# A macaron stack on one core: local attention with scores ahead of the turning and values by head, first attention with its chunks behind the turning

## The diff under test

In the local attention the scores of run u+3 are issued ahead of the turning of run u. The values matmul of a pair becomes one matmul for each head: 64 value columns against that head's 64 query columns, to that head's half of the partitions. Both runs of a tile write columns of one PSUM bank, and a single ScalarE copy of 128 x 512 takes the tile; VectorE's copy is gone. In the first attention the chunk is made right behind the turning, and both halves of the values of the unit before come in the odd step.

```diff
--- before.py
+++ after.py
@@ -671,11 +671,12 @@
         if s + 2 < STEPS0:
             scores(s + 2)
         turn(s)
-        if u:
-            values(u - 1, j)
         c = s % (BATCH * KTILES)
         if pair + 1 < PAIRS0 and c < CHUNKS0:
             make(pair + 1, c)
+        if u and j % 2:
+            values(u - 1, j - 1)
+            values(u - 1, j)
     for j in range(KTILES):
         values(STEPS0 // KTILES - 1, j)
     for g in range(GROUPS):
@@ -2177,18 +2178,18 @@
             if half == 0:
                 way = t % SHIFTED
                 pe.wait_ge(k.sem(f"lf_early{way}"), 32 * (ll * len(range(way, TILES, SHIFTED)) + t // SHIFTED + 1))
-            if u >= 2:
-                pe.wait_ge(k.sem("lf_out_copied"), unit + u - 1)
-                pe.wait_ge(k.sem("lf_out_low"), unit + u - 1)
+                if t >= 2:
+                    pe.wait_ge(k.sem("lf_out_copied"), tile + t - 1)
             keys = b["v"][:, t + 1, :] if half else b["shifted"][:, t % SHIFTED, :]
             for c in range(PAIRS):
-                o = pe.matmul(k.ps[:, 4 + half, c * P:(c + 1) * P], keys[:, c * P:(c + 1) * P], b["pT"][:, half, c, :],
-                              start=True, stop=True)
+                for h in range(2):
+                    o = pe.matmul(k.ps[h * HDL:(h + 1) * HDL, 4 + t % 2, c * P + half * WINDOW:c * P + (half + 1) * WINDOW],
+                                  keys[:, (2 * c + h) * HDL:(2 * c + h + 1) * HDL],
+                                  b["pT"][:, half, c, h * WINDOW:(h + 1) * WINDOW], start=True, stop=True)
             o.then_inc(k.sem("lf_values"), 1)
 
         def project_out(t):
-            pe.wait_ge(k.sem("lf_out_copied"), unit + 2 * t + 2)
-            pe.wait_ge(k.sem("lf_out_low"), unit + 2 * t + 2)
+            pe.wait_ge(k.sem("lf_out_copied"), tile + t + 1)
             if t:
                 pe.wait_ge(k.sem("lf_added"), tile + t)
             for c in range(PAIRS):
@@ -2199,9 +2200,9 @@
         for u in range(DEEP):
             scores(u)
         for u in range(RUNS):
-            turn_probs(u)
             if u + DEEP < RUNS:
                 scores(u + DEEP)
+            turn_probs(u)
             if u:
                 values(u - 1)
             if u % 2 and u > 1:
@@ -2311,26 +2312,22 @@
             a.activation(b["pT"][:, u % 2, :, :].rearrange("p c r -> p (c r)"), k.ps[:, 2 + u % 2, :], ACT.Copy)\
                 .then_inc(k.sem(COPIED[0]), 1)
 
-        def out_copy(u):
-            t, half = divmod(u, 2)
-            a.wait_ge(k.sem("lf_values"), unit + u + 1)
+        def out_copy(t):
+            a.wait_ge(k.sem("lf_values"), unit + 2 * t + 2)
             if t >= 2:
                 a.wait_ge(k.sem("lf_out_projected"), tile + t - 1)
-            to, src = (x.rearrange("p (c r) -> p c r", c=PAIRS) for x in (b["oT"][0:HDL, t % 2, :], k.ps[0:HDL, 4 + half, :]))
-            a.activation(to[:, :, half * WINDOW:(half + 1) * WINDOW], src[:, :, 0:WINDOW], ACT.Copy)\
-                .then_inc(k.sem("lf_out_copied"), 1)
+            a.activation(b["oT"][:, t % 2, :], k.ps[:, 4 + t % 2, :], ACT.Copy).then_inc(k.sem("lf_out_copied"), 1)
 
         exps(0)
         exps(1)
         for u in range(RUNS):
-            if u > 1:
-                out_copy(u - 2)
+            if u % 2 and u > 1:
+                out_copy(u // 2 - 1)
             if u + 2 < RUNS:
                 exps(u + 2)
             if u % 2 == 0:
                 copy(u)
-        out_copy(RUNS - 2)
-        out_copy(RUNS - 1)
+        out_copy(TILES - 1)
 
         for i in range(2):
             a.wait_ge(k.sem("lf_shifted"), 2 * ll + i + 1)
@@ -2451,14 +2448,6 @@
             v.tensor_copy(b["pT"][:, u % 2, :, :].rearrange("p c r -> p (c r)"), k.ps[:, 2 + u % 2, :])\
                 .then_inc(k.sem(COPIED[1]), 1)
 
-        def out_copy(u):
-            t, half = divmod(u, 2)
-            v.wait_ge(k.sem("lf_values"), unit + u + 1)
-            if t >= 2:
-                v.wait_ge(k.sem("lf_out_projected"), tile + t - 1)
-            to, src = (x.rearrange("p (c r) -> p c r", c=PAIRS) for x in (b["oT"][HDL:P, t % 2, :], k.ps[HDL:P, 4 + half, :]))
-            v.tensor_copy(to[:, :, half * WINDOW:(half + 1) * WINDOW], src[:, :, WINDOW:P]).then_inc(k.sem("lf_out_low"), 1)
-
         def add(t):
             v.wait_ge(k.sem("lf_out_projected"), tile + t + 1)
             v.tensor_tensor(b["y"][:, t, :], k.ps[:, OUT_HOME, 0:P], b["y"][:, t, :], ALU.add).then_inc(k.sem("lf_added"), 1)
```

## The program it belongs to

```python
# first attention: 16 heads of 64, batch 4, 512 tokens
p = softmax(q @ k.T / 8); att = p @ v; x = x + xn + gelu(att) @ w_post   # xn: x normed, the input of q, k, v

# local attention: 8 heads of 64, windows of 64 queries,
# keys are the window before and the own one (128 keys)
q, k = xpos(l2norm(q) * qs), xpos(l2norm(k) * ks)
sim = einsum('bhwid,bhwjd->bhwij', q * 8, k)      # 64 x 128 per head and window
sim = where((i < j) | (i > j + 64) | (j == -1), -max, sim)
out = einsum('bhwij,bhwjd->bhwid', softmax(sim), v)
x = x + out @ wo
```

## The kernel as it stood

| what | before |
|---|---|
| time, median of 3 | 3970.22 us (3959.37 to 3976.15) |
| profiled execution, its time and span | 3961.28 us, span 3959.5 us |
| TensorE, VectorE, ScalarE busy, share of the span | 77%, 56%, 39% |
| chain that ended last, by engine | PE 60%, DVE 21% |
| first attention, 172 to 660 us: TensorE busy, clock | 485.59 of 488 us, 1.00 |
| one pass of local attention, 1935 to 2075 us: TensorE, VectorE, ScalarE busy, clock | 106.24, 84.07, 73.87 of 140 us, 0.98 |
| idle time of VectorE before L2435, waiting for L2162 (whole span) | 198.4 us |
| idle time of TensorE before L2171, waiting for L2445 (whole span) | 116.0 us |

### Its profile

One profiled execution on the slowest core, in us unless ns is written; L12 is line 12 of the kernel. 1 busy time (PEld: TensorE's weight loads), 2 busy tenths in 40 slices (PEclk: granted clock), 3 DMA queues, 4 the chain that ended last, 5 costly groups with the idle time before them and its releaser, 6 DMA issues.

```text
span 3959.5 us, 53435 instructions
## 1 busy us (share of the span) xinstructions
PE 3036.1 (77%) x17760; PEld 1907.7 (48%) x17760; DVE 2231.6 (56%) x6100; ACT 1538.6 (39%) x3901; POOL 267.3 (7%) x416
## 2 busy tenths in 40 slices
PE   4699999557777769997778776463639289899699
PEld 4444445535645644444565564461439234444344
DVE  1376765257658655766766764237424455566545
ACT  2466666235535523554544552111102012355222
POOL 2100000110000000000000000321030300111000
PEclk7899999789989988998999997787759589899699
DMA  4200000430100100001010011451027135000044
GB/s 147 90 1 1 1 1 1 130 93 6 31 26 4 33 16 0 1 1 35 12 25 26 12 25 57 151 151 54 25 77 216 28 82 122 11 1 1 4 103 111
DMA packets 98560, 189.39 MB, mean 48 GB/s; under 512 B 14976, under 2 KB 61184, under 8 KB 93696
## 3 DMA queue, kind: packets, MB, share of 16 engines
q1 hardware_dynamic: 89824, 168.76, 15.4%
q0 software_dynamic: 7424, 16.86, 1.4%
q10 hardware_dynamic: 1056, 0.52, 0.0%
HBM read 148.53 MB, written 20.53 MB: 43 GB/s over the span
## 4 chain that ended last, share of the span: by engine, by line
PE 60%; DVE 21%; issue 4%; POOL 4%; DMA 4%; ACT 3%; DVEq 2%; SPq 0%; POOLq 0%; ACTq 0%
PE ps L1588 6%; PE ps L936 5%; PE ps L1331 4%; PE ps L633 3%; PE ps L645 3%; PE ps L950 3%; PE ps L2162 3%; PE ps L658 3%; PE ps L964 3%; PE ps L1599 3%; DVE arena L2435 2%; POOL slots_in L333 2%; POOL arena L339 2%; PE ps L2230 2%; DVE arena L2445 2%
## 5 line engine op out<-in xcount | busy, mean ns | idle before, releaser
L950 PE MATMUL ps<-arena 32*128 32x512 f32 (+3 forms) x1024 | 330.3, 586 | 9.9 <-ACT arena L1068 9.7
L936 PE MATMUL ps<-arena 32*128 32x512 f32 (+3 forms) x1024 | 328.4, 595 | 10.0 <-DVE arena L1119 4.8
L1068 ACT ACTIVATE arena<-ps 128x512 f32<-128x512 f32 (+3 forms) x384 | 199.2, 549 | 275.8 <-DVE ps L1155 139.1
L1588 PE MATMUL ps<-xT,arena 128*128 128x512 f32 x544 | 257.9, 598 | 1.4 <-ACT arena L233 1.4
L2435 DVE CUSTOM_DVE_ANT_0 arena<-ps,arena 128x128 f32<-128x128 f32 x512 | 118.1, 287 | 198.7 <-PE ps L2162 198.4
L763 DVE TENSOR_REDUCE arena<-ps 128x2 f32<-128x1024 f32 x128 | 156.8, 1225 | 124.8 <-PE ps L633 124.5
L2137 PE MATMUL ps<-ident,arena 128*128 128x128 f32 x1024 | 144.3, 299 | 87.5 <-DVE arena L2419 82.4
L2303 ACT ACTIVATE arena<-arena 128x128 f32<-128x128 f32 x512 | 197.5, 388 | 5.0 <-DVE arena L2435 5.0
L936 PEld LDWEIGHTS ps<-arena 32*128 32x128 f32 x1024 | 146.6, 198 | 106.6 <-DVE arena L1122 61.3
L2137 PEld LDWEIGHTS ps<-ident,arena 128*128 128x128 f32 x1024 | 131.6, 208 | 134.0 <-DVE arena L2419 133.8
L2127 PE MATMUL ps<-arena,xT 128*128 128x512 f32 x384 | 179.1, 607 | 10.4 <-DMA arena<-in_lf_scales 7.7
(11 more groups left out here) (303 smaller groups left out, 6540.9 us busy)
## 6 DMA issues: line engine op xcount, KB each, us to landing
arena<-in_l_w SPq DMA_DIRECT2D x80, 512.0 KB, 4.2
arena<-gates_dram SPq DMA_DIRECT2D x64, 512.0 KB, 6.6
arena<-in_l_w SPq DMA_DIRECT2D x48, 514.0 KB, 4.6
arena<-arena SPq DMA_DIRECT2D x128, 128.0 KB, 2.3
arena<-slots_in SPq DMA_DIRECT2D x32, 256.0 KB, 3.0
arena<-in_l_w SPq DMA_DIRECT2D x34, 192.0 KB, 2.4
slots_out<-arena SPq DMA_DIRECT2D x20, 260.0 KB, 5.6
slots_in<-arena POOLq DMA_DIRECT2D x16, 256.0 KB, 10.9
```

The costliest lines, as they stand in the source:

```text
L936: pe.matmul(k.ps[:, MAX_BANKS[mm % len(MAX_BANKS)], 0:cols], b["q"][group(j), g, bt * SEQ + t * P:bt * SEQ + (t + 1) * P], b["k"][group(j) ...
L950: o = pe.matmul(k.ps[:, bank, first:SEQ], b["k"][group(j), g, bt * SEQ + t * P:bt * SEQ + (t + 1) * P], b["q2"][group(j), it % 2, first:SE ...
L1068: a.activation(to[:, first:SEQ], k.ps[:, bank, first:SEQ], ACT.Exp).then_inc(k.sem("fa_exp"), 1)
L1588: o = pe.matmul(k.ps[:, 4 + 2 * (step % 2) + half, :], weights(step)[:, half * P:(half + 1) * P], k.xT[:, g * GROUP:(g + 1) * GROUP], star ...
```

## Forecast, written ahead of the run

The prediction took TensorE's own work to bound the local attention once its waits were filled: 110 us less there, 11 us more in the first attention, about 98 us less in sum, so 3872 us, range 3845 to 3912.

## Measured

Change in run time: -4.4%.

The kernel after takes 3790.57 us (median of 4 runs, 3788.53 to 3792.34), the kernel before 3967.38 us (4 runs). The ratio is 0.9555 with a 95% interval of 0.9536 to 0.9573, so 177 us or 4.5% less. Forecast were 3872 us and 98 us less.

A forecast was written before the change was run, and what follows sets the result against it.

The forecast's parts named there:

- the order of the scores in the local attention: Local attention: scores of run u+3 put into TensorE's wait for norming; a pair 8.15 to about 6.3 us, 110 us less.
- TensorE's own work: Local attention: what binds after the change, 6.2 us per pair of runs from turning, scores, values and projection.
- the forecast's 4.7: Local attention: VectorE's work in a pair of runs, about 4.7 us, below TensorE's 6.2.
- 0.1 us of reserve: Local attention: 0.1 us left over on top of 6.2 us, giving a pair of about 6.3 us.
- The narrow values matmuls bring no gain and no loss: Local attention values: twice as many matmuls with half the columns, counted as no loss and no gain.
- wrong sign: First attention: new order removes nothing as TensorE is 99.5% busy, and a wait makes it 11 us longer.
- a wait in the steps without a chunk: First attention, even steps: 2.07 us of work against 2.6 us until normed; 0.5 us on 22 steps, 11 us more.
- four pairs that the forecast left out: Local attention: the forecast multiplied 1.85 us by some 60 pairs in four passes.
- strongest way to a slower kernel: Local attention: narrow values matmuls cost 0.145 us each, a pair 8.9 us, kernel about 4025 us; slower overall given 0.03.

## Looking back

### Why the prediction was wrong: the main cause held, its size and two smaller steps did not

The forecast was 98 us less, 3872 us with a range of 3845 to 3912; measured were 177 us less, 3790.57 us.

**The main cause is the order of the scores in the local attention.** There the work goes in runs of 64 queries: scores, maxima, exponentials, norming, turning (the transposition of the probabilities), values; two runs make a pair. With the scores of run u+3 ahead of the turning of run u as the only edit, the kernel took 3819.92 us beside 3968.07 us of before: 148 of the 177 us. TensorE used to stand until VectorE had normed the probabilities, and VectorE then stood until TensorE had made the scores. The forecast named this mechanism, and its claim that TensorE's own work is what binds afterwards also held: a pair of runs went from 8.15 to 5.89 us with no wait left in it. VectorE had 4.2 us of work in a pair of the kernel after (21.1 of 27.9 us busy), less than the forecast's 4.7, and didn't bind.

**The step that failed there is the size of TensorE's own work.** The forecast put 110 us for this edit (1.85 us times 60 pairs); it was 2.26 us times 64 pairs, 145 us. It had summed 6.2 us from the groups of the old order and added 0.1 us of reserve; the work took 5.89 us. A turning takes 0.49 us from start to start and not 0.58, and the values ahead of the projection 0.89 and not 0.99. A group behind or ahead of one of another shape (the rows and columns of the array that its matmuls use) takes longer, and turning, values and projection here all have 128*128. But a pair has four changes of shape in the old order and four with the scores ahead, so their number isn't what shrank. The single starts in the traces show what the old groups held besides: the second matmul of a turning starts 165 ns behind the first both behind a wait and behind a change of shape, where the later ones follow at 109 ns, and in the old order the turnings stood behind a wait and the values behind the scores. With the scores ahead a change stands before the turning, where the wait was, and none before the values. This reading rests on the rows; no run isolated it.

**"The narrow values matmuls bring no gain and no loss" was wrong, but by less than their own shortening.** The edit makes one matmul for each head of 64 value columns by 64 queries, where a pair of heads had one of 128 by 128. A run's values fell from 0.99 to 0.62 us. 0.27 us of this is that two neighbouring matmuls that write different halves of the partitions overlap: with the same matmuls in an order in which most neighbours use the same half, they took 0.89 us and the kernel 30.5 us more. The forecast inferred their cost from the scores, 16 instructions in 1.09 us; but those stream 128 columns and these 64. What the edit brings in the end is 5.89 to 5.58 us a pair, 0.31 us or about 20 us in all (the four passes went from 391.3 us with the scores ahead alone to 370.5 us with both), less than the 0.65 us that the two runs' values give: now turning and values no longer share a shape, and the turning takes 0.59 us again and the projection 1.09. That part hangs on the new order: with the values by head alone the kernel took 3968.12 us, as before, as TensorE's waits grew by what the values saved (1.11 and 0.62 us to 1.58 and 0.90).

**The first attention was forecast with the wrong sign.** Its steps hold scores, a turning, values and, in 84 of 128 steps, a chunk of the next pair of heads' queries, keys or values. The forecast argued that a TensorE busy for 99.5% of the stage leaves a new order nothing to remove, and added 11 us for a wait in the steps without a chunk. The wait came (0.45 us before the norming's result, 6.58 us for two steps and not 6.18; 0.40 times the 22 such pairs of steps is 9 us). But the stage got 13.3 us shorter. The failing step is to take the busy share for a floor: a group that reads as busy from end to end still got shorter by its place alone. With only the chunk moved behind the turning, the stage was 15.5 us shorter and the kernel took 3954.85 us beside 3968.07; each of the 84 steps with a chunk got 0.18 us shorter. Turning and chunk use the array in one shape, and TensorE changes shape three times in such a step and no longer four. That it is the shape, and not some other trait of the neighbour, is borne out in the local attention: a turning between scores and values takes 0.49 us while the values have its shape, and 0.59 us with the narrow ones. Making both halves of a unit's values in the odd of two steps, the stage's other edit, then cost 2.3 us net.

The Trainium skill, "TensorEngine Tiling (Array Packing)", section "Key Properties", says that a change of the tiling mode drains TensorE and that different tiles can run in parallel. The times agree with both: about 0.18 us for a change that falls away, and 0.62 against 0.89 us for the same values matmuls with and without neighbours in different tiles.

The sum closes within what the runs scatter: from 98 us, 35 more for the order of the scores (about 26 for the shorter pair, the rest for four pairs that the forecast left out), 20 for the values and 24 for the sign of the first attention (from 11 more to 13 less) make 177 us.

**The forecast's strongest way to a slower kernel** had each narrow matmul instruction cost as much as a wide one, 0.145 us. Over a whole group of 16, the changes of shape at its ends included, an instruction took 38 ns, and 56 without the overlap.

### What to carry to other kernels

When two engines wait for each other in turn, look for work of the one that needs nothing from the other at that point and issue it ahead of the wait; shortening work that lies outside that round gives nothing until the round is broken. Once an engine binds, its floor is no sum of the groups of the old order: read groups from start to start, look what stands ahead of and behind each (a wait, a change of the array's shape), and count the changes, since a busy TensorE can still gain by having groups of one shape stand together. Small matmuls pay most when neighbours use different halves of the array: here the order of the heads alone was worth 30.5 us.

### What the runs showed of the hardware

- A change of shape costs about 0.18 us of TensorE (15.5 us over 84 steps), and the profile shows it as busy time, not as a wait: about half of it lengthens the group ahead, half the group behind (turning 1.02 to 0.93 us, chunk 1.06 to 0.96). Its sign in the timeline is a weight load that starts no earlier than its group, with "issue" before it (0.17 us behind a turning, 0.76 or more behind matmuls of 512 columns); with one shape on both sides the chunk's weight load started at 383.43, ahead of its matmul at 383.54.
- Narrow matmuls (128 rows, 64 columns of weights, 64 streamed, float32): within a group an instruction starts every 29 ns in the mean with halves in turn, every 58 ns in the same half; the 128 x 128 ones with 128 streamed columns start every 112 ns.
- The idle column understates a wait of TensorE: 1.11 us was worth 1.28, and 0.62 was worth 0.69 (the projection took 1.68 us to the start of the next turning, 0.99 us to the next group with the scores ahead alone). The column starts at the end shown for the group ahead, 1.16 us behind its start for the values and 1.06 for the projection, and the next group can start 0.99 us behind it.
- The clock had a small part. Each pass of the local attention in the kernel before began with two waits of TensorE of about 2 us. In the fourth pass (they end at 2239.16 and 2243.25) the granted clock fell behind the first of them from 2.4 to 1.2 GHz and was full again from 2248; columns are the stretch, its length, busy us and count of PE, PEld, DVE, ACT and POOL, granted clock, DMA share and GB/s:

```profile
2236.00:2240.00 4.00, 1.94 (x30) 1.54 (x26) 3.01 (x24) 3.52 (x19) 0.00 (x0) 1.00 0.02 4
2240.00:2244.00 4.00, 2.00 (x20) 1.57 (x16) 1.72 (x10) 3.31 (x16) 0.00 (x0) 0.53 0.00 0
2244.00:2248.00 4.00, 3.77 (x26) 2.95 (x24) 1.57 (x10) 0.22 (x2) 0.00 (x0) 0.61 0.00 0
```

Scores at the low clock took 1.97 us and not 1.09. The third pass did the same, the first kept its full clock through the same waits. The two lasted 134.2 and 133.9 us, the first 132.4, so about 1.5 us a pass go with the low clock. In the kernel after all four passes began at full clock. By these lengths the clock is an estimated 3 or 4 of the 177 us.
